# Third stage of a fused two-layer convolution on eight cores: alternating mix banks, halves stored by units, four output places, VectorE takes half of each eviction

**Profile.** How to read it: one execution, slowest core, us unless ns; L and a number is a source line. 1 busy time by engine, 2 the same in 40 slices (tenths; PEclk the granted TensorE clock), 3 DMA queues, 4 the chain that set the end, 5 groups by cost and what they waited for, 6 DMA issues and landing times. The chain is left out here.

```text
span 694.2 us, 15483 instructions; the slowest of 8 cores (678.4 to 694.2 us)
## 1 busy us (share of the span) xinstructions
PE 604.3 (87%) x6385; PEld 538.4 (78%) x6385; DVE 451.0 (65%) x980; ACT 378.3 (54%) x685; POOL 114.0 (16%) x100
## 2 busy tenths in 40 slices
PE   3298979997999979999988997998995996997873
PEld 3298979997999979999986875777972982992831
DVE  0376768985787857878896977971894175076070
ACT  5693573955839367593504701675565446446434
POOL 0330601406033140513371000000000000000000
PEclk9599989999999989999997998999999887787767
DMA  8699992899818996379667998996668997966327
GB/s 256 231 266 280 251 300 65 268 271 253 297 41 297 276 259 224 116 216 276 175 151 153 223 225 239 252 198 164 216 190 306 222 177 309 188 148 243 122 81 284
DMA packets 192878, 151.18 MB, mean 218 GB/s; under 512 B 167572, under 2 KB 172456, under 8 KB 191528
## 3 DMA queue, kind: packets, MB, share of 16 engines
q1 hardware_dynamic: 191672, 148.50, 80.7%
q10 hardware_dynamic: 1136, 1.68, 0.8%
HBM read 68.33 MB, written 56.68 MB: 180 GB/s over the span
## 5 line engine op out<-in xcount | busy, mean ns | idle before, releaser
L459 PE MATMUL ps<-region,big 128*128 128x128 f32 x1392 | 167.0, 284 | 16.5 <-DVE high_low L602 12.5
L459 PEld LDWEIGHTS ps<-region,big 128*128 128x128 f32 x1392 | 164.7, 200 | 17.7 <-issue 17.4
L1155 DVE STREAM_TRANSPOSE big<-big 128x1024 f32<-128x1024 f32 x48 | 102.4, 2239 | 100.7 <-ACT big L819 100.7
L945 PE MATMUL ps<-region,high_low 128*128 128x192 f16 x1280 | 124.4, 268 | 16.1 <-ACT wts L830 16.1
L945 PEld LDWEIGHTS ps<-region,high_low 128*128 128x128 f16 x1280 | 121.7, 107 | 21.0 <-issue 20.0
L361 ACT ACTIVATE region<-big 128x1024 f16<-128x1024 f32 x96 | 100.6, 1049 | 23.4 <-DMA big<-x_gram 23.1
L512 PE MATMUL ps<-region,high_low 128*128 128x64 f16 x512 | 98.6, 193 | 0.1
L819 ACT COPY big<-ps 128x384 f32<-128x384 f32 x128 | 61.4, 480 | 67.6 <-PE ps L945 67.6
L648 DVE SCALAR_TENSOR_TENSOR region<-ps,tscale,region 128x512 f32<-128x512 f32 x119 | 86.9, 747 | 16.7 <-PE ps L519 15.8
L964 PE MATMUL ps<-big,inv_sb 32*64 32x512 f32 x768 | 60.7, 699 | 8.5 <-DVE big L1155 4.8
L384 ACT ACTIVATE big<-ps 128x504 f16<-128x504 f32 x88 | 50.1, 589 | 25.6 <-PE ps L459 24.5
(11 more groups left out here) (204 smaller groups left out, 877.3 us busy)
## 6 DMA issues: line engine op xcount, KB each, us to landing
big<-x_gram SPq DMA_DIRECT2D x96, 512.0 KB, 6.9
kept<-high_low SPq DMA_DIRECT2D x8, 3072.0 KB, 20.1
out<-big SPq DMA_DIRECT2D x24, 512.0 KB, 3.8
out<-wts SPq DMA_DIRECT2D x24, 512.0 KB, 4.1
pre_turned<-high_low SPq DMA_DIRECT2D x4, 1536.0 KB, 21.2
high_low<-pre_turned SPq DMA_DIRECT2D x4, 1536.0 KB, 7.3
big<-by_frequency SPq DMA_DIRECT2D x1, 3264.0 KB, 15.6
big<-by_frequency SPq DMA_DIRECT2D x3, 768.0 KB, 20.6
```

Source lines behind the costliest of these rows:

```text
L459: mm = pe.matmul(psD[b % 4][:, P * q:P * (q + 1)], xring[:, i % XRING, 4 * (b % 2) + q, :], fwd_sb[:] if b < unscaled(t) else fwd_scale[:, ...
L945: mm = pe.matmul(dst, hl[:, s, x, :], W[:, k, w, :], start=(w == 0 and s > 0), stop=(w == WTILES - 1))
L1155: dve.transpose(v, v).then_inc(turned, 1)
```

**Old kernel.**

- median of 3 runs: 691.98 us (691.56 to 694.46)
- profiled execution: 695.98 us, span 694.2 us on core 5
- spans of the eight cores: 678.4 to 694.2 us
- mean granted TensorE clock: 0.906 (cores 4 and 5) to 0.94
- PE busy: 604.3 us (87% of the span)
- DVE busy: 451.0 us (65%)
- ACT busy: 378.3 us (54%)
- DMA queue of loads and stores: 148.50 MB, 80.7% of 16 engines

**Task.**

```python
def _L0_conv_ref(x, w_proj, fft_filter):          # layer 1 is the same with its own weights
    P = 8
    y = jnp.einsum('oc,bchw->bohw', w_proj, x)
    b, c, H, W = y.shape                          # no padding is needed at 256 x 256
    yp = y.reshape(b, c, H // P, P, W // P, P).transpose(0, 1, 2, 4, 3, 5)
    f = jnp.fft.rfft2(yp.astype(jnp.float32)) * fft_filter
    yp = jnp.fft.irfft2(f, s=(P, P))
    return yp.transpose(0, 1, 2, 4, 3, 5).reshape(b, c, H, W)

def reference(x, L0_conv_w_proj, L0_conv_fft_filter, L1_conv_w_proj, L1_conv_fft_filter):
    x = x + _L0_conv_ref(_gn(x), L0_conv_w_proj, L0_conv_fft_filter)   # _gn: 32 groups, eps 1e-5
    x = x + _L1_conv_ref(_gn(x), L1_conv_w_proj, L1_conv_fft_filter)
    return x                                      # x: (4, 192, 256, 256) float32
```

**Change tried.**

- The mix banks are no longer banks 4 to 7 always: `mix_bank` takes the set that the unit inverted next doesn't need first. The mix that follows an inverse waits for unit 4's eviction, not for unit 5's.
- A half buffer is laid out by units (6 units x 32 slots x 32 channels, each contiguous), so that a unit needs one 32-channel transposed block instead of two blocks 96 channels apart. The column order of the second layer's operand and of the bias row follows it.
- Output places: the plain buffer (units 0 and 3), the weights' buffer (units 1 and 5), and the blocks of units 0 and 2 of the half just inverted (units 2 and 4).
- ScalarE evicts the first half of a unit, VectorE the second, each with a semaphore of its own. VectorE does this for all six units of tile t and only then transposes the first half of tile t+1, which it did during the inverse before. For the last tile it transposes all six blocks and then evicts.

```diff
--- before.py
+++ after.py
@@ -68,7 +68,6 @@
 HALVES = 3
 WTILES = 5
 GRAM_END = GROUPS_K * 3 * CH
-ORING = 2
 
 
 def slots_of(k):
@@ -78,6 +77,10 @@
     g, i = divmod(k - SINGLES, 2)
     return [SINGLES + 4 * g + i, SINGLES + 4 * g + i + 2]
 
+
+O_PLAIN, O_WEIGHTS, O_MIXED = range(3)
+O_HOMES = (O_PLAIN, O_WEIGHTS, O_MIXED)
+O_HOME = [O_PLAIN, O_WEIGHTS, O_MIXED, O_PLAIN, O_MIXED, O_WEIGHTS]
 
 TILE_ORDER = [n // 2 + OWN * (n % 2) for n in range(TILES)]
 
@@ -166,9 +169,9 @@
         second_made, bias_ready, rows_made = sem("second_made"), sem("bias_ready"), sem("rows_made")
         both_ready, w_high, w_low, w_turned = sem("both_ready"), sem("w_high"), sem("w_low"), sem("w_turned")
         low_stored, high_stored, hl_in = sem("low_stored"), sem("high_stored"), [sem(f"hl_in{c}") for c in range(LOADS)]
-        mix_ready, mix_left, turned, inv_ready, o_done = (
-            sem(n) for n in ("mix_ready", "mix_left", "turned", "inv_ready", "o_done"))
-        o_out = [sem(f"o_out{i}") for i in range(ORING)]
+        mix_ready, mix_left, turned, inv_ready, first_out, second_out = (
+            sem(n) for n in ("mix_ready", "mix_left", "turned", "inv_ready", "first_out", "second_out"))
+        o_out = [sem(f"o_out{i}") for i in range(len(O_HOMES))]
 
         class Count:
 
@@ -262,9 +265,9 @@
 
 
         hl = flat16.rearrange("p (s x n) -> p s x n", s=SLOTS, x=GROUP)
-        mixed = big[:, 0:HALVES * BLOCK * CH].rearrange("p (h s c) -> p h s c", h=HALVES, c=CH)
-        oring = [v.rearrange("p (q n) -> p q n", n=P)
-                 for v in (big[:, HALVES * BLOCK * CH:HALVES * BLOCK * CH + WIDE * P], wts[:].rearrange("p i r c -> p (i r c)"))]
+        mixed = big[:, 0:HALVES * BLOCK * CH].rearrange("p (h u s c) -> p h u s c", h=HALVES, u=WIDES, c=2 * WIDE)
+        out_plain = big[:, HALVES * BLOCK * CH:HALVES * BLOCK * CH + WIDE * P]
+        out_weights = wts[:].rearrange("p i r c -> p (i r c)")
         rows_more = sb("rows_more", [P, CH])
 
         psD = [ps[:, i, :] for i in range(4)]
@@ -703,8 +706,15 @@
         ps_carried = psm[:, 16:22].rearrange("p (r m) -> p m r", m=3)
         ps_gm1, ps_gv1 = psm[:, 8:10], psm[:, 10:12]
         ps_bias = psm[0:1, 32:32 + CH]
-        psM = [ps[:, 4 + i, 0:UNIT * CH] for i in range(4)]
         psO = [[ps[:, 4 * i + r, :] for r in range(ROWS)] for i in range(2)]
+
+        def mix_bank(t, c, n):
+
+            inverted = max(t - 1 + c, 0)
+            return ps[:, 4 * (1 - inverted % 2) + n % 4, 0:UNIT * CH]
+
+        def inverse_set(t, u):
+            return (t + u) % 2
         HALF_UNITS = UNITS // 2
         TURN_AFTER = [3, 7, 11, 14, GROUPS_K - 1]
         TURN_FROM = {g: last + 1 for g, last in zip(TURN_AFTER, [-1, *TURN_AFTER])}
@@ -728,6 +738,28 @@
 
         def half_of(t, c):
             return mixed[:, (2 * t + c) % HALVES]
+
+        def out_home(t, u):
+
+            if O_HOME[u] == O_MIXED:
+                v = half_of(t, 1)[:, u - 2:u].rearrange("p u s c -> p (u s c)")
+            else:
+                v = out_plain if O_HOME[u] == O_PLAIN else out_weights
+            return v.rearrange("p (q n) -> p q n", n=P)
+
+        def stored_there(t, u):
+
+            return 32 * (O_HOME.count(O_HOME[u]) * t + O_HOME[:u].count(O_HOME[u]))
+
+        def half_unit(t, u, h):
+
+            first = 4 * inverse_set(t, u) + 2 * h
+            src = ps[:, first:first + 2, :].rearrange("p r (n q) -> p q r n", q=WIDE)
+            return out_home(t, u)[:, :, HALF * h:HALF * h + HALF].rearrange("p q (r n) -> p q r n", r=2), src
+
+        def by_unit(v):
+
+            return v.rearrange("p (a u i) -> p u a i", a=2, i=WIDE)
 
         with nc.Block() as block:
             @block.sync
@@ -766,13 +798,14 @@
                     next_loads(t + 2, [0])
                     for u in range(WIDES):
                         m = t * WIDES + u
-                        sp.wait_ge(o_done, 2 * m + 2)
+                        sp.wait_ge(first_out, m + 1)
+                        sp.wait_ge(second_out, m + 1)
                         for j in range(2):
                             sp.dma_start(out[t, 2 * u + j],
-                                         oring[m % ORING][:, CPAIRS * j:CPAIRS * (j + 1), :]).then_inc(o_out[m % ORING], 16)
+                                         out_home(t, u)[:, CPAIRS * j:CPAIRS * (j + 1), :]).then_inc(o_out[O_HOME[u]], 16)
                     next_loads(t + 2, range(1, LOADS))
-                for s in range(ORING):
-                    sp.wait_ge(o_out[s], 32 * len(range(s, OWN * WIDES, ORING)))
+                for home in O_HOMES:
+                    sp.wait_ge(o_out[home], 32 * O_HOME.count(home) * OWN)
 
             @block.gpsimd
             def _(pool):
@@ -813,21 +846,21 @@
 
                 def leave(t, c):
                     half = half_of(t, c)
+                    if t >= 2 and c == 0:
+
+                        act.wait_ge(o_out[O_MIXED], 32 * O_HOME.count(O_MIXED) * (t - 1))
                     for i in range(HALF_UNITS):
                         n = UNITS * t + HALF_UNITS * c + i
                         act.wait_ge(mix_ready, n + 1)
-                        act.copy(half[:, UNIT * i:UNIT * (i + 1), :].rearrange("p s c -> p (s c)"), psM[n % 4]).then_inc(mix_left, 1)
+                        act.copy(half[:, :, UNIT * i:UNIT * (i + 1), :],
+                                 mix_bank(t, c, n).rearrange("p (s u c) -> p u s c", s=UNIT, u=WIDES)).then_inc(mix_left, 1)
 
                 def finish(t, u):
-                    m = t * WIDES + u
-                    if m >= ORING:
-                        act.wait_ge(o_out[m % ORING], 32 * (m // ORING))
-                    for h in range(2):
-                        act.wait_ge(inv_ready, 4 * m + 2 * h + 2)
-                        first = 4 * (m % 2) + 2 * h
-                        src = ps[:, first:first + 2, :].rearrange("p r (n q) -> p q r n", q=WIDE)
-                        dst = oring[m % ORING][:, :, HALF * h:HALF * h + HALF].rearrange("p q (r n) -> p q r n", r=2)
-                        act.activation(dst, src, ACT.Copy, scale=FIN[:, t:t + 1]).then_inc(o_done, 1)
+                    if stored_there(t, u) and O_HOME[u] != O_MIXED:
+                        act.wait_ge(o_out[O_HOME[u]], stored_there(t, u))
+                    act.wait_ge(inv_ready, 4 * (t * WIDES + u) + 2)
+                    dst, src = half_unit(t, u, 0)
+                    act.activation(dst, src, ACT.Copy, scale=FIN[:, t:t + 1]).then_inc(first_out, 1)
 
                 for kind, t, h in phases():
                     if kind == "mix":
@@ -901,7 +934,7 @@
                     pe.wait_ge(second_made, GROUP_OF[g] + 1)
                     if g >= RING2:
                         pe.wait_ge(w_low, g - RING2 + 1)
-                    la, lb, lpack = layer_operands(g)
+                    la, lb, lpack = (by_unit(l) for l in layer_operands(g))
                     banks = [psW[2 * (g % RING2) + i] for i in range(2)]
                     for i, l in enumerate((la, lb)):
                         for r in range(2):
@@ -933,11 +966,12 @@
                             pe.wait_ge(mix_left, n - 3)
                         if t and c and i == 0:
 
-                            pe.wait_ge(o_done, 2 * WIDES * t)
+                            pe.wait_ge(first_out, WIDES * t - 1)
+                            pe.wait_ge(second_out, WIDES * t - 1)
                         for j in range(UNIT):
                             s = UNIT * v + j
                             k = FREQ_OF[s]
-                            dst = psM[n % 4][:, CH * j:CH * j + CH]
+                            dst = mix_bank(t, c, n)[:, CH * j:CH * j + CH]
                             if s == 0:
                                 row = slice(BLOCK * t, BLOCK * t + 1)
                                 pe.matmul(dst, ones[row, :], bias_row[row, :], start=True, stop=False, tile_position=(BLOCK * t, 0))
@@ -949,20 +983,18 @@
                     two = [half_of(t, c) for c in range(2)]
                     for u in range(WIDES):
                         m = t * WIDES + u
-                        if u % 2 == 0:
-                            pe.wait_ge(turned, BLOCKS * (2 * t + 1) + u + 2)
+                        pe.wait_ge(turned, WIDES * (2 * t + 1) + u + 1)
                         if u == 1:
 
                             pe.wait_ge(mix_left, min(UNITS * (t + 1) + HALF_UNITS, MIXES))
                         for c in range(2):
                             for a in range(2):
                                 for r in range(ROWS):
-                                    if m >= 2 and c == 0 and a == 0:
-                                        pe.wait_ge(o_done, 2 * (m - 2) + r // 2 + 1)
+                                    if m >= 2 and c == 0 and a == 0 and r % 2 == 0:
+                                        pe.wait_ge((first_out, second_out)[r // 2], m if u == 0 else m - 1)
                                     rows = slice(BLOCK * r, BLOCK * r + BLOCK)
```

(33 more changed lines are left out.)

**Effect.** New time over old: 0.9745, so faster.

The changed kernel took 678.43 us (median of 4 runs) beside 693.01 us for the kernel before on the same chip; the ratio is 0.9745, 95% interval 0.9695 to 0.9796. It is faster by 14.6 us between the medians and by 17.7 us by the ratio (0.0255 of 693.0). The medians are over all executions, while a ratio leaves out those in which one die ran at a lower clock or which were over 1.5% longer than the fastest of their kernel; of the experiment with the stores on GpSimd one execution of four is left.

What follows compares the result with a forecast made beforehand. Third-stage inverses were bound by eviction, store and the free output buffer, not TensorE. Savings of 19 us in inverses and 3.6 in mixes, 22.6 less 5 for queue and clock, gave 17.6 us: 674.5 us, range 667 to 684.

Steps and rivals of the forecast that it cites:

- an inverse takes as long as TensorE needs: Third-stage inverses: six units at 2.28 us are 13.7 us of TensorE, so each inverse shrinks to about 14.5 us.
- 14.5 us an inverse: Third-stage inverses: each shrinks from 20.8 to about 14.5 us, 6.3 less, three times: 19 us.
- the queue still full: Inverse of tile 1: its stores, beginning earlier, find the queue full behind four transposing loads; 3 us taken off.
- The rival that the forecast named: Third stage: full DMA engines return saved time as load waits, last tile's evictions add 3 us: 695 us; slower 0.03.
- judged harmless: Unit evictions: ScalarE's half takes 1.06 us, VectorE's less than 2.1 us; neither outlasts TensorE's 2.28 us.
- the last stretch at 32.6 us: Last tile: VectorE transposes 12.7 us before evicting, TensorE starts 2.1 us sooner, 6 MB of stores remain; stays near 32.6 us.
- 2 us off for a lower clock: Whole kernel: 2 us of the saving taken off for a lower granted clock where TensorE idles less.
- 1.2 us a mix for the lost gap: Mixes behind the inverses: 17.41 us against 16.2 without a gap ahead; 1.2 us, three times, 3.6 more saved.

**Why the prediction came out right, and which of its terms did not.**

**The bound was the output place.** The forecast said that in each inverse TensorE waits for eviction, store and free buffer, and that four places end that. Shown: with the places alone added to layout and banks the kernel went from 684.98 to 668.28 us (ratios to the kernel before 0.9851 and 0.9644), and taken away from the full change they cost 1.3% (0.9874 against 0.9745). This is the main cause of the gain. The two inverses whose stores were issued at once fell from 21.5 and 21.1 us to 10.8 and 12.8 on one core, with TensorE busy throughout.

**The alternating banks are the second cause, and the forecast had no term of their own for them.** It folded them into "an inverse takes as long as TensorE needs". With banks and layout the ratio was 0.9851, with the layout alone 0.9968. In the means of the eight cores the banks took 5.7 us out of the inverses, as the mix no longer waits for the eviction of unit 5, and 3.6 us out of the mixes.

**14.5 us an inverse was mis-sized in both directions.** Tiles 0 and 2 saved 10.7 and 8.3 us on one core, not 6.3: the forecast took TensorE's 2.28 us a unit from a stretch at a granted clock of 0.77, and at a clock of 1.00 a unit takes 1.8 (10.8 us for six). Tile 1 saved nothing (22.4 to 22.2 us there, 22.3 to 23.9 in the mean of the eight cores), where the forecast took 3 us off 6.3 for "the queue still full". It had the mechanism: SyncE was inside transposing loads until 567.8 us and issued the first store 7.5 us after its unit was evicted, so unit 3, which shares the place of unit 0, waited 10.5 us. It had the size wrong: on this core the inverse began 10 us earlier than before, but the four loads ended only 3.2 us earlier, as they began 7.2 us earlier and took 36.7 us instead of 32.7.

**Two other ways of issuing did not win it back.** With the first quarter of the load of tile 3 moved behind the stores of tile 1, that inverse and the mixes ahead of it took 7.6 us less in the mean of the eight cores, and the mixes behind it and the next inverse took 7.2 us more. With the stores issued by GpSimd the stores no longer stood behind SyncE's loads, and then landed 10 us after their issue; the two inverses and two mixes took 66.5 us against 63.9 on the same core. In the changed kernel the busy share of the DMA engines is 1.06 to 1.21 in every stretch from the mix behind the inverse of tile 0 to the one ahead of the inverse of tile 2, which fits an account in which the transfers share them and a wait can only move. It is argued and not shown: the stores from GpSimd also went through a queue of another kind, and the best kernel here moves the same bytes 7 us faster. The Trainium skill ("DMA: Bandwidth & Descriptors", section "Issuing engines are not separate DMA queues") says that DMAs started by different engines run on the same 16 DMA engines and interleave, and that starting them from several engines saves only the time of issuing. This case's trace agrees: the 7.5 us that the first store waited for SyncE were saved, and the sum did not shorten, with 66.5 us beside 63.9. The rival that the forecast named, that the saved time comes back as mixes waiting for loads, is real but small: 2.9 us in one mix on this core, none to 2.4 us on the other cores.

**VectorE's half was judged harmless and is not.** The forecast compared its eviction with TensorE's 2.28 us a unit, and there it was right (1.28 us measured, ScalarE 1.11 us for its own half). The Trainium skill ("VectorE: DVE Perf Modes", section "Why PSUM operands drop a tier") says that 32-bit data read from PSUM gets no speed-up mode on VectorE; the 1.28 us for 1,024 elements agrees with it, at 0.8 elements per ns and partition. The miss is in the last tile and in the mixes. The forecast kept the last stretch at 32.6 us, and it measured 33.1 us; but with the places and ScalarE alone it is 26.7 us, since the first store leaves after 6.8 us and not after 13.1. The forecast saw that VectorE transposes first and set off against it only the earlier start of TensorE. In the means of the eight cores VectorE's half saves 3.2 us in the three inverses, and costs 6.2 in the last stretch and 4.9 in the mixes, mostly at a lower granted clock. As a whole the kernel without it is faster, 0.9644 against 0.9745. That VectorE could evict in the last tile between its transposes was not tried.

**The clock.** The forecast took 2 us off for a lower clock where TensorE idles less. On core 3 before, the mixes behind an inverse took 15.4 to 15.8 us at granted clocks of 0.84 to 0.86, and those ahead of one 13.3 us at 1.00. So the forecast's 1.2 us a mix for the lost gap was rather low, and the first mix behind an inverse did take 13.3 us after the change. The other two took 15.1 and 15.9 us at 0.86 and 0.81, and the mix ahead of the inverse of tile 2 went from 13.3 us to 15.9: there the lower clock took back what the missing gap gave. Core 5, at a lower clock than core 3 in the execution before, went the other way, from 15.86 us in the mix of tile 3 to 13.31 after, so there is a spread among cores. That less idling lowers the clock is not what the runs show. On one chip, in the executions that the ratios use, the mean granted clock of the eight cores was 0.935 to 0.938 in the kernel before, and 0.943 to 0.945 in the two kernels with layout, banks and ScalarE alone, which idle less; with VectorE's half it was 0.930 to 0.939 there, and in the changed kernel, on its own chip, 0.929 and 0.932. Why it was lower with VectorE's half stays open.

Together: 17.5 us were forecast from 692.0, and 14.6 between the medians, or 17.7 by the ratio, were measured. On core 3 larger savings in two tiles (19.0 us) stood against almost none in the third, 2.9 us of load wait, 1.7 us of lower clock in the mixes and 1.0 us in the last stretch. The mechanism was right, and the place of the gain was; that the sum came so near is in part luck, as its errors were of opposite sign.

**What to carry to other kernels.**

Where an evicting engine waits for a store, count free output places before splitting the eviction: the data just consumed can be a place, and two such places were worth 2.1% here, while halving a 2.1 us eviction that TensorE's own 1.8 to 2.3 us a unit largely hid cost 1%. Work added to a second engine is priced in the last iteration too, where that engine's other work stands ahead of it and nothing follows to hide it. And when waits fall, look at which in-order queue the freed engine meets next, and test an order by the sum of all stretches that share the DMA engines, not by the one that it shortens.

**What the runs showed of the hardware.**

- A 128x1,024 float32 transpose in 32x32 blocks, in place, took 2.24 us (mean 2,239 ns) with the block's rows 192 elements apart and 2.05 to 2.09 us where the block is contiguous, in all kernels with the new layout. In the loop it lay off the path. In the last tile one stood ahead of the inverse, and in the changed kernel all six stood ahead of VectorE's first eviction.
- Stores issued by GpSimd (a software_dynamic queue) beside transposing loads issued by SyncE: the stores of the third stage landed 7.3 to 10.4 us after their issue in the median, but one store took 43.6 us on one core and one load 43.7 us on another. Where all were in SyncE's queue, the longest wait of an evicting engine for a store in the changed kernel was 13.5 us.
- A transposing load of a quarter tile held SyncE's queue for 9.2 us in the changed kernel (36.66 us for four; 32.73 on the same core before), while two stores of 0.5 MB took 0.8 to 1.0 us where little else was in the queue.
- The granted clock differs by core in one execution: in the changed kernel, from 595 to 605 us of each core's own time, it was 1.00 on cores 0, 1, 4 and 5 and 0.81 on cores 2, 3, 6 and 7, though TensorE was busy on all eight. The 160 matmuls of a mix took 13.3 us at the one and 15.9 at the other.
